# Attention sums of a GAT layer formed feature-major, and the order of two ScalarE steps in an additive-attention loop

**Trace summary.** One profiled execution on the slowest core, in us unless ns is written; L12 is line 12 of the kernel. 1 busy time (PEld: TensorE's weight loads), 2 busy tenths in 40 slices (PEclk: granted clock), 3 DMA queues, 4 the chain that ended last, 5 costly groups with the idle time before them and its releaser, 6 DMA issues. The chain is left out here.

```text
span 5710.4 us, 84770 instructions
## 1 busy us (share of the span) xinstructions
PE 3983.4 (70%) x18200; PEld 2330.7 (41%) x18200; DVE 2872.5 (50%) x7918; ACT 1430.3 (25%) x3396; POOL 2966.7 (52%) x2967
## 2 busy tenths in 40 slices
PE   3488593888898823999999999325666666666525
PEld 2132242444454402444444444114554555555401
DVE  7798524333333354555555555544444444444447
ACT  0222202334334302333333333011111111111125
POOL 0000002777777630655555555305888888888810
PEclk9999795888878756999999999565555555555557
DMA  1122242222222202333333333026666666666540
GB/s 31 34 66 65 73 141 51 69 69 69 69 68 69 56 1 68 105 98 98 97 97 97 97 97 88 1 81 121 98 95 96 95 96 96 96 97 94 88 99 12
DMA packets 515407, 447.75 MB, mean 78 GB/s; under 512 B 175623, under 2 KB 430678, under 8 KB 515030
## 3 DMA queue, kind: packets, MB, share of 16 engines
q0 software_dynamic: 180992, 211.97, 20.7%
q1 hardware_dynamic: 334294, 234.52, 15.1%
HBM read 336.65 MB, written 109.55 MB: 78 GB/s over the span
## 5 line engine op out<-in xcount | busy, mean ns | idle before, releaser
L744 POOL DMA_INDIRECT gathered<-table,idx x1088 | 1037.9, 954 | 1632.1 <-DMA idx<-in_src_rows 1125.9
L1282 POOL DMA_INDIRECT sums<-gathered,idx x808 | 1308.8, 1620 | 417.6 <-issue 229.3
L1388 PE MATMUL bank<-zact,att_cells 128*64 128x512 f32 (+1 forms) x1212 | 682.5, 675 | 0.7 <-ACT zact L1449 0.5
L744 POOL DMA_INDIRECT wide<-table,idx x528 | 503.7, 954 | 248.2 <-issue 133.5
L1208 PE MATMUL bank<-msg,gathered 128*128 128x128 f32 x1616 | 418.8, 441 | 263.3 <-DVE msg L1250 263.3
L1494 DVE TENSOR_REDUCE neg_raw<-bank 80x1 f32<-80x512 f32 (+1 forms) x404 | 276.6, 685 | 603.1 <-PE bank L1388 603.1
L1455 ACT ACTIVATE msg<-bank,neg_top 80x512 f32<-80x512 f32 (+1 forms) x404 | 275.7, 682 | 1121.7 <-DVE neg_top L1496 1120.1
L1208 PEld LDWEIGHTS bank<-msg,gathered 128*128 128x128 f32 x1616 | 359.7, 327 | 316.3 <-DVE msg L1250 162.6
L1268 DVE TENSOR_TENSOR idx<-picked,partial 128x4 int32<-128x4 f32 x202 | 33.4, 165 | 806.1 <-DMA sums<-gathered,idx 805.3
L1190 PE MATMUL bank<-w_L_gnn_k2f_W,edge_rows 64*128 64x128 f32 x1616 | 418.8, 438 | 9.2 <-DMA edge_rows<-in_attr_rows 9.2
L1224 ACT COPY gathered<-bank 128x512 f32<-128x512 f32 x202 | 118.2, 585 | 1112.3 <-DMA sums<-gathered,idx 1105.1
(11 more groups left out here) (312 smaller groups left out, 6360.0 us busy)
## 6 DMA issues: line engine op xcount, KB each, us to landing
zact<-in_src_flat SPq DMA_DIRECT2D x202, 256.0 KB, 3.5
dst_row<-local_rows SPq DMA_DIRECT2D x606, 64.0 KB, 2.8
edge_rows<-in_attr_rows SPq DMA_DIRECT2D x202, 128.0 KB
gathered<-table,idx POOLq DMA_INDIRECT x1088, 2.8
sums<-gathered,idx POOLq DMA_INDIRECT x808, 3.6
sums<-wide SPq DMA_DIRECT2D x8, 1600.0 KB
counts<-wide SPq DMA_DIRECT2D x4, 3000.0 KB, 13.0
counts<-fm_ab SPq DMA_DIRECT2D x4, 3000.0 KB, 12.5
```

The costliest lines, as they stand in the source:

```text
L744: pool.indirect_dma_start(out=g[:, j, :], out_offset=None, in_=table, in_offset=bass.IndirectOffsetOnAxis(ap=k.idx[t.slot][:, j:j + 1], ax ...
L1282: pool.indirect_dma_start(out=k.sums[t.two][j], out_offset=bass.IndirectOffsetOnAxis(ap=k.idx[t.slot][:, j:j + 1], axis=0), in_=out_rows(t ...
L1388: mm = pe.matmul(score_bank(t), a.att[h][:, :], k.zact[t.two][:, h, :], start=False, stop=(h == a.zs - 1))
```

**Starting point.**

| | before |
|---|---|
| median of 3 runs | 5712.72 us (5707.79 to 5712.81) |
| the profiled execution | 5712.08 us |
| its span | 5710.4 us |
| PE busy | 3983.4 us (70%) |
| PEld busy | 2330.7 us (41%) |
| DVE busy | 2872.5 us (50%) |
| ACT busy | 1430.3 us (25%) |
| POOL busy | 2966.7 us (52%) |
| mean granted TensorE clock | 0.755 |

**Reference program.**

```python
def additive(x, row, col, W, att):            # 4 heads of 32 features
    projected = (x @ W).reshape(N, 4, 32)
    src, dst = projected[row], projected[col]
    scores = einsum('ehc,hc->eh', tanh(src + dst), att)
    scores = exp(scores - max(scores, axis=0))
    out = segment_sum(src * scores[:, :, None], col, N)
    return out / maximum(segment_sum(scores, col, N), 1e-12)[:, :, None]

def gat(h, src, dst, Wl, bl, Wr, br, att):    # 2 heads of 128 features
    xl, xr = (h @ Wl + bl).reshape(n, 2, 128), (h @ Wr + br).reshape(n, 2, 128)
    e = leaky_relu(xl[src] + xr[dst], 0.2)
    alpha = segment_softmax(einsum('ehd,hd->eh', e, att), dst, n)
    return segment_sum(xl[src] * alpha[..., None], dst, n).mean(axis=1)
```

**Modification.** In GAT the gathered rows of one head (128 edges by 128 features) become the stationary operand and that head's 32 weight columns the moving one: 8 matmuls a tile in place of 4, into one bank of features by cells. ScalarE copies the 20 used columns of each head from there to `partial`. The copy to `tile_rows`, the two transposes of `turn_sums`, VectorE's `keep_sums` and their waits are gone. Some stages change places: on PE `turn_top` before `turn`, on DVE `best_of_nodes` before `edge_weights`. In the additive loop ScalarE's list has `activate` (tanh) before `raise_scores` (exponential).

```diff
     def sum_bank(t):
-        return k.bank[6][0:cells, 0:width] if gat else k.bank[6 + t.two][:, 0:cells]
-
-    def turned_bank(t):
-        return k.bank[7][:, 0:heads * cells]
+        return k.bank[6 if gat else 6 + t.two][:, 0:cells]
...
                 def turn_top(t):
                     pe.wait_ge(cells_ready, t.t + 1)
                     wait_count(pe, best, t.t)
                     wait_count(pe, top_kept, t.t)
-                    wait_count(pe, kept, t.t - 1)
...
                 def sums(t):
                     pe.wait_ge(weight_ready, t.t + 1)
-                    wait_count(pe, copied if gat else kept, t.t if gat else t.t - 1)
+                    wait_count(pe, kept, t.t if gat else t.t - 1)
+                    pe.sem_inc(sums_begun, 1)
                     g = gathered(k, t.slot, width)
-                    if gat:
-                        for j in range(SUB):
-                            mm = pe.matmul(sum_bank(t), weights(t)[:, j, :], g[:, j, :], start=(j == 0),
-                                           stop=(j == SUB - 1))
-                    else:
-                        for j in range(SUB):
-                            mm = pe.matmul(sum_bank(t), g[:, j, :], weights(t)[:, j, :], start=(j == 0),
-                                           stop=(j == SUB - 1))
+                    for j in range(SUB):
+                        for z in range(a.zs):
+                            own = cells // a.zs
+                            mm = pe.matmul(sum_bank(t)[:, z * own:(z + 1) * own], g[:, j, z * F:(z + 1) * F],
+                                           weights(t)[:, j, z * own:(z + 1) * own], start=(j == 0 and z == 0),
+                                           stop=(j == SUB - 1), skip_group_check=True)
                     mm.then_inc(sums_ready, 1)
-
-                def turn_sums(t):
-                    pe.wait_ge(copied, t.t + 1)
-                    wait_count(pe, kept, t.t)
-                    pe.wait_ge(best, min(t.t + 2, k.tiles) if isinstance(t.t, int) else t.t + 2)
-                    pe.sem_inc(turns_begun, 1)
-                    for h in range(heads):
-                        mm = pe.transpose(turned_bank(t)[:, h * cells:(h + 1) * cells],
-                                          k.tile_rows[t.two][:, h * F:(h + 1) * F], k.ident[0:cells, 0:cells])
-                    mm.then_inc(sums_turned, 1)
                 if gat:
-                    over_tiles(pe, k.tiles, [(3, scores), (5, turn_sums), (1, features), (4, sums), (3, turn),
-                                             (3, turn_top)], head=2, ring=DEEP)
+                    over_tiles(pe, k.tiles, [(3, scores), (1, features), (4, sums), (3, turn_top), (3, turn)], head=2, ring=DEEP)
...
-                def copy_sums(t):
-                    act.wait_ge(sums_ready, t.t + 1)
-                    wait_count(act, sums_turned, t.t - 1)
-                    act.copy(k.tile_rows[t.two][:, :], sum_bank(t)).then_inc(copied, 1)
-
                 def keep_sums(t):
                     act.wait_ge(sums_ready, t.t + 1)
+                    if gat:
+                        m = act.copy(a.partial[:, :, bass.ds(t.t, 1), :].rearrange("p z t n -> p z (t n)"),
+                                     sum_bank(t).rearrange("p (z c) -> p z c", z=heads)[:, :, 0:WIN])
+                    else:
...
                 if gat:
-                    over_tiles(act, k.tiles, [(3, raise_scores), (1, activate), (4, copy_sums)], head=2, ring=DEEP)
+                    over_tiles(act, k.tiles, [(3, raise_scores), (1, activate), (4, keep_sums)], head=2, ring=DEEP)
                 else:
-                    over_tiles(act, k.tiles, [(2, raise_scores), (1, activate), (4, keep_sums)], head=2, ring=DEEP)
+                    over_tiles(act, k.tiles, [(1, activate), (2, raise_scores), (4, keep_sums)], head=2, ring=DEEP)
...
-                def keep_sums(t):
-                    dve.wait_ge(sums_turned, t.t + 1)
-                    dve.tensor_copy(a.partial[:, :, bass.ds(t.t, 1), :].rearrange("p z t n -> p z (t n)"),
-                                    k.bank[7][:, 0:heads * (cells + stride)].rearrange(
-                                        "p (z c) -> p z c", z=heads)[:, :, 0:WIN]).then_inc(kept, 1)
                 if gat:
-                    over_tiles(dve, k.tiles, [(3, tops), (5, keep_sums), (0, onehots), (1, leaky),
-                                              (3, edge_weights), (3, best_of_nodes)], head=2, ring=DEEP)
+                    over_tiles(dve, k.tiles, [(3, tops), (0, onehots), (1, leaky), (3, best_of_nodes),
+                                              (3, edge_weights)], head=2, ring=DEEP)
```

More of the change, by code:

```diff
@@ L245, in load_everything @@
     k.raised = [k.msg[i][:, :, :].rearrange("p j f -> p (j f)") for i in range(2)]
-    k.tile_rows = [k.sb(f"tile_rows{i}", [k.soft2.cells, HEADS2 * F]) for i in range(2)]
     k.top_cells = [k.sb(f"top_cells{i}", [k.soft2.cells, WIN]) for i in range(2)]
@@ L1313, in sum_bank @@
     def sum_bank(t):
-        return k.bank[6][0:cells, 0:width] if gat else k.bank[6 + t.two][:, 0:cells]
-    def turned_bank(t):
-        return k.bank[7][:, 0:heads * cells]
+        return k.bank[6 if gat else 6 + t.two][:, 0:cells]
     def top_bank(t):
-        return k.bank[7][0:heads, 256:256 + WIN]
+        return k.bank[7][0:heads, 0:WIN]
     def weights(t):
@@ L1329, in attend @@
         idx_loaded, gathers_begun, rows_loaded = gather_sems(st, DEEP)
-        loads_begun, scores_begun, turns_begun = st.sem("loads_begun"), st.sem("scores_begun"), st.sem("turns_begun")
+        loads_begun, scores_begun, turns_begun, sums_begun = st.sem("loads_begun"), st.sem("scores_begun"), st.sem("turns_begun"), st.sem("sums_begun")
         dst_loaded = [st.sem(f"dst_loaded{i}") for i in range(DEEP)]
@@ L1337, in attend @@
         sums_ready, kept = st.sem("sums_ready"), st.sem("kept")
-        copied, sums_turned = st.sem("copied"), st.sem("sums_turned")
         cells_ready, top_turned, top_kept, best = (st.sem("cells_ready"), st.sem("top_turned"),
@@ L1456, in raise_scores @@
                                    accum_out=k.weight_sum[0:cells, bass.ds(t.t, 1)]).then_inc(raised_ready, 1)
-                def copy_sums(t):
-                    act.wait_ge(sums_ready, t.t + 1)
-                    wait_count(act, sums_turned, t.t - 1)
-                    act.copy(k.tile_rows[t.two][:, :], sum_bank(t)).then_inc(copied, 1)
                 def keep_sums(t):
                     act.wait_ge(sums_ready, t.t + 1)
[L1465 to L1469, removed]
+                    if gat:
+                        m = act.copy(a.partial[:, :, bass.ds(t.t, 1), :].rearrange("p z t n -> p z (t n)"),
+                                     sum_bank(t).rearrange("p (z c) -> p z c", z=heads)[:, :, 0:WIN])
+                    else:
+                        c = F // heads
+                        for h in range(heads):
+                            m = act.copy(a.partial[h * c:(h + 1) * c, 0, bass.ds(t.t, 1), :].rearrange(
+                                "p t n -> p (t n)"),
+                                sum_bank(t)[h * c:(h + 1) * c, h * stride:h * stride + WIN])
                     m.then_inc(kept, 1)
                 if gat:
-                    over_tiles(act, k.tiles, [(3, raise_scores), (1, activate), (4, copy_sums)], head=2, ring=DEEP)
+                    over_tiles(act, k.tiles, [(3, raise_scores), (1, activate), (4, keep_sums)], head=2, ring=DEEP)
                 else:
-                    over_tiles(act, k.tiles, [(2, raise_scores), (1, activate), (4, keep_sums)], head=2, ring=DEEP)
+                    over_tiles(act, k.tiles, [(1, activate), (2, raise_scores), (4, keep_sums)], head=2, ring=DEEP)
             @block.vector
@@ L1512, in best_of_nodes @@
                     dve.wait_ge(top_turned, t.t + 1)
-                    wait_count(dve, sums_turned, t.t - 1)
                     dve.tensor_copy(k.rows[0:heads, bass.ds(t.t * WIN, WIN)], top_bank(t)).then_inc(top_kept, 1)
```

**Forecast.** PE was taken to bound the GAT loop at 6.41 us a tile; 0.27 us (transposes) plus 0.5 us (sums) made 0.77 us, times 202 tiles 155 us, giving 5560 us, range 5495 to 5680.

**After the run.** Slower: a run takes 1.5% more time than it did.

The kernel after takes 5793.49 us (median of 7 runs, 5790.53 to 5799.21), the kernel before in the same session 5712.06 us (median of 8, 5702.43 to 5716.03). The ratio is 1.0148, 95% interval 1.0136 to 1.0159: slower by 1.5%, outside the range of the prediction. The profiled execution has a span of 5797.3 us, 86.9 us more than the 5710.4 of before.

The account below looks back on a forecast made before the run.

Parts of the forecast that it names:

- The sum of the prediction: GAT loop: 0.27 + 0.5 = 0.77 us off each tile, to 5.64 us; over 202 tiles 155 us.
- PE bounds the GAT loop: GAT loop: PE's rows follow without a gap, 6.41 us a tile, at a granted clock of 0.9 or more.
- The pair of transposes: PE in a GAT tile: two transposes are removed, saving 0.27 us a tile.
- A sum instruction with 32 moving columns: GAT sums on PE: 0.085 us each, 1.35 us for 16, 0.5 us less than the 1.87 us before.
- the shorter turn of the weights: PE in GAT: a narrower transpose at 0.10 us (0.46 us for 4), taken as showing fewer moving columns shorten an instruction.
- this case: GAT sums: if an instruction can't go below 0.125 us, they cost 2.0 us; gain only 0.14 us a tile, 28 us.
- The strongest way to a slower end: GAT loop: short matmuls lower the clock to 0.8, 5.64 us become 7.0, total about 5835 us; chance of slower 0.08.
- The additive loop runs at the pace of GpSimd's gathers: Additive loop: already at POOL's 5.04 us a tile, so another order on ACT gives 0.
- The copies on ScalarE and VectorE: GAT loop: the copies on ACT and DVE hang off the path; no time was counted for them.

**Why the prediction was wrong.**

The main cause: with the gathered rows as stationary operand, each of a GAT tile's 16 sum instructions moves only 32 columns, yet takes 0.119 us, so PE spends 1.9 of 6.2 us on instructions that stream little; behind some of these the granted clock falls from 2.4 to 1.2 GHz for about 3.4 us (five times in 80 us), which makes a mean of 0.90 in the loop in place of 1.00, and the four wide score matmuls that follow take 3.3 to 3.6 us in place of 1.93. The sum of the prediction had no term for this: it put the clock's cost at nothing and took 0.77 us off each tile, where the mean tile grew by 0.41 us (6.39 to 6.80). With 64 moving columns in the same instructions, half of them unwanted, the clock stayed at 1.00 and the kernel took 5673.5 us, against 5793.5 with 32 and 5884.9 with 20.

Point by point:

- PE bounds the GAT loop, without a gap, at 6.41 us a tile: right, and right after the change as well. PE is busy for 300.00 of 300 us in both.
- The pair of transposes goes, 0.27 us: right. Together with the sums' change it leaves a full-clock tile of 6.18 us, 0.23 less.
- A sum instruction with 32 moving columns takes 0.085 us, so the sums shrink by 0.5 us: wrong, a mis-sized term of the sum. I took the 0.12 to 0.13 us of the additive loop's instruction (128 stationary columns, 80 moving) as something that fewer moving columns would shorten, going by the shorter turn of the weights, a transpose of another kind (its 0.10 us is right by the starts of the rows; the 0.46 us for 4 given with it is their duration, which overlaps the next row). It was a floor already: the pitch is 0.118 us with 20 moving columns, 0.119 with 32 and 0.121 with 64. The sums grew by 0.03 us. The prediction named this case and priced it at 28 us of gain; at full clock it is 0.23 x 202 = 46 us.
- That floor may be the load of the stationary operand, which is 128 columns wide whatever moves; the runs vary only the moving side, so this is argued here and not shown. The Trainium skill, page "TensorE: Matmul & The Clock Gate", section "LDWEIGHTS (loading the stationary operand)", gives a load as its columns over 1.2 GHz; an estimate from that formula is 107 ns for 128 columns. The 118 to 121 ns measured at the full clock lie a little above it. Two rows of the kernel before don't fit the formula: the turn of the weights, which also loads 128 columns (on 64 partitions), takes 0.10 us an instruction, a little under the estimate, and the additive loop's sums (128 stationary columns, 80 moving) take 0.124 us an instruction at a clock of 1.00 but 0.231 us at 0.50, so their floor grows with a lower clock:

```profile
1401.77 1.92 PE L1420 MATMUL bank<-edge_rows,wide 128*128 128x80 f32 x8
...
1403.62 0.65 PE L1385 MATMUL bank<-onehot_t,far 64*80 64x512 bf16 x1
...
1408.02 1.06 PE L1420 MATMUL bank<-edge_rows,gathered 128*128 128x80 f32 x8
1409.01 0.41 PE L1385 MATMUL bank<-onehot_t,far 64*80 64x512 bf16 x1
```

```profile
1401.80:1403.60 1.80, 1.80 (x10) 1.67 (x8) 0.81 (x2) 0.08 (x1) 1.50 (x2) 0.50 0.34 88
1408.10:1409.00 0.90, 0.90 (x10) 0.82 (x8) 0.78 (x2) 0.49 (x2) 0.59 (x2) 1.00 0.28 73
```

- The strongest way to a slower end is that short matmuls leave PE less occupied and the clock falls, with a chance of 0.08 for a slower kernel: the clock did fall, though PE is no less busy in the profile, and the chance was far too small. The fall was milder than said: the clock fell to 0.90, not to 0.8, and the price is 6.80 - 6.18 = 0.62 us a tile, 125 us over 202 tiles. Less the 46 us gained, that is 79 us; the loop lost 80.7.
- The two mistakes are one in the reasoning. If an instruction costs 0.12 us whatever it moves, then PE also streams little while it runs. I let a busy PE stand for one that streams: that rows follow one another without a gap says nothing of how many columns stream in them. The kernel before held a hint: in its additive loop, whose sums also load 128 columns to move 80, PE is busy for 88% of the time (901.57 of 1020 us) and the mean clock is 0.83. PE has gaps there, which GAT has not, and why that loop's clock is low was not tested here.
- The Trainium skill, page "TensorE: Matmul & The Clock Gate", section "Part 1: The HAM clock gate (the "warmup" mystery)", says that the clock is throttled by default and activity releases it, with levels of 1.2 and 2.4 GHz. The trace agrees on the two levels. The page ties the low level to an idle engine; here the clock fell 5 times in 80 us with PE busy throughout as the profile counts it, and the measurement decides.
- The additive loop runs at the pace of GpSimd's gathers, so the order on ScalarE gives nothing: right. It took 1011.6 us after and 1011.1 before, and the kernel before with all the new stage orders and the old sums took 5713.4 us, ratio 1.0003 (0.9993 to 1.0013). With the new sums and the old orders it took 5799.1 us.
- The copies on ScalarE and VectorE hang off the path: consistent, as PE has no gap before or after. DVE's work in 300 us fell from 165.3 to 149.1 us, but more than half of that is only that fewer tiles pass in 300 us: a tile takes 3.52 us of DVE before and 3.38 after.

**What to carry to other kernels.**

When an orientation of a matmul is chosen, count what each instruction streams for the time it takes: turning operands so that the result needs no transpose is worth little if each wide stationary load then serves only a few moving columns. Where PE is the bound and at its full clock, treat that clock as part of the budget, and after any change that thins the stream look at the granted clock over short windows, not at PE's busy share, which reads 100% either way. If the thin form is wanted for its layout, filling its instructions with unwanted columns, as far as their time stays flat, can be nearly free: here it turned a loss of 1.5% into a gain of 0.7%.

**What the runs showed of the hardware that was not expected.**

- At the full clock the time of the float32 sum instruction with 128 stationary columns is nearly flat in the moving columns: 0.118 us for 20, 0.119 for 32, 0.121 for 64, and 0.124 for 80 in the additive loop of the kernel before. At the lower clock that last one takes 0.231 us.
- The granted clock falls while the profile counts PE busy without a pause. In the same loop, with the same number of instructions, its mean is 0.84 with 20 moving columns in the sums, 0.90 with 32 and 1.00 with 64. How the chip weighs activity isn't told by these runs.
- Each step to fewer columns was slower: 5884.9, 5793.5 and 5673.5 us for 20, 32 and 64 columns.
